# The down bias and the sums over experts from kept scores split into a high and a low part

## The edit

The kept scores are written a second time, to a tile `RT2` of fp32r: the high part on partitions 0 to 63, the rest (score minus high part) on partitions 64 to 127. VectorE makes both after the scaling of chunk 0. The down bias is loaded to both halves of the partitions, into the not yet used buffer of the broadcast scores; ScalarE writes its high part (`bdown_hi`, both halves), and GpSimd its low part (`bdown_lo`, 64 partitions, in the place of the router weights), before the weights' low part of chunk 2. The sums take `RT2` against two columns of ones, from chunk 27 instead of 25, and VectorE reads them after the scaling of chunk 7 instead of chunk 5. The bias product of each accumulator is then two fp32r matmuls: `bdown_hi` on 128 rows, `bdown_lo` on 64. TensorE waits for VectorE's read of the sums only before the last accumulator, whose bank held them.

```diff
@@ -1642,9 +1642,15 @@
         RT = sb("RT", [E, T])
         fs_dram = nc.dram_tensor("fs_scratch", (E, T), F32, kind="Internal").ap()
         fnorm = sb("fnorm", [P, NT])
-        bdown = sb("bdown", [E, D])
+
+        RT2 = sb("RT2", [P, T], F32R)
+        bdown_hi = sb("bdown_hi", [P, D], F32R)
+
+        bdown_lo = [w[0:E].rearrange("p c e -> p (c e)") for w in (ffx.wr_hi, ffx.wr_lo)]
 
         scores = sb("scores", [P, 2, T])
+
+        bdown = scores[:, 0, 0:D]
         d_raw = sb("d_raw", [P, 2, D])
         gated = sem("gated")
         EARLY = 8
@@ -1693,6 +1699,7 @@
         sort_x, sort_y = buf_c[:, 0:HT], buf_c[:, HT:T]
         small = sb("small", [P, 16, 8])
         ones = sb("ones", [P, P])
+        ones_r = sb("ones_r", [P, 2], F32R)
         rowcount = sb("rowcount", [P, E])
         psU = ctx.enter_context(nc.psum_tensor("ff_psU", [P, T], F32))
         psG = ctx.enter_context(nc.psum_tensor("ff_psG", [P, T], F32))
@@ -1709,6 +1716,9 @@
 
         small_in = sem("small_in")
         ones_done = sem("ones_done")
+        bdhi_done = sem("bdhi_done")
+        bdlo_done = sem("bdlo_done")
+        rtlo_done = sem("rtlo_done")
         up_done = sem("up_done")
         gate_done = sem("gate_done")
         silu_done = sem("silu_done")
@@ -1757,7 +1767,8 @@
 
             for dst, src in ((br, "router_bias"), (bup, "up_bias"), (bgate, "gate_bias"), (diag, "diag"), (tq_of, "tq_of")):
                 sp.dma_start(dst[:], w[src]).then_inc(small_in, 16)
-            sp.dma_start(bdown[:], w["down_bias"]).then_inc(small_in, 16)
+            for half in range(2):
+                sp.dma_start(bdown[half * E:(half + 1) * E, :], w["down_bias"]).then_inc(small_in, 16)
             for s in range(2):
                 sp.dma_start(d_raw[:, s], w["down"][s]).then_inc(d_in[s], 16)
             with sp.Fori(1, KEPT // 2 + 1) as pair:
@@ -1769,6 +1780,8 @@
             sp.wait_ge(kept_ready, 1)
             sp.dma_start(fs_dram, RT[:]).then_inc(fs_stored, 16)
             sp.wait_ge(fs_stored, 16)
+            sp.wait_ge(bdhi_done, 1)
+            sp.wait_ge(bdlo_done, DC)
             load_scores(sp, 0, 0)
             load_scores(sp, 1, 1)
             for c in range(KEPT + 2, NC):
@@ -1829,7 +1842,7 @@
 
             ffx.ln.roots(act, 1, slice(NT - ffx.NQ, NT))
             ffx.hi_part(act, LAST, psX)
-            act.wait_ge(small_in, 96)
+            act.wait_ge(small_in, 112)
             act.wait_ge(logits_done, 1)
             nc.scalar.activation(buf_a[0:E, :], psR[0:E, :], ACT.Identity, bias=br[:]).then_inc(logits_saved, 1)
             split(1, 1)
@@ -1839,6 +1852,7 @@
 
             split(2, 0)
             gates(1)
+            nc.scalar.activation(bdown_hi[:], bdown, ACT.Copy).then_inc(bdhi_done, 1)
             with act.Fori(1, (NC - 2) // 2) as pair:
                 c = 2 * pair
                 split(c + 1, 1)
@@ -1862,12 +1876,19 @@
         @block.gpsimd
         def _(pool):
             nc.gpsimd.memset(ones[:], 1.0).then_inc(ones_done, 1)
+            nc.gpsimd.memset(ones_r[:].bitcast(F32), 1.0).then_inc(ones_done, 1)
 
             def split(c, s):
                 pool.wait_ge(whi_done, c + 1)
                 nc.gpsimd.tensor_tensor(w_lo[:, s], w_raw[:, s], w_hi[:, s].bitcast(F32), ALU.subtract).then_inc(wlo_done, 1)
 
             split(1, 1)
+            pool.wait_ge(bdhi_done, 1)
+            pool.wait_ge(logits_done, 1)
+            for d in range(DC):
+                own = slice(d * P, (d + 1) * P)
+                nc.gpsimd.tensor_tensor(bdown_lo[d], bdown[0:E, own], bdown_hi[0:E, own].bitcast(F32), ALU.subtract
+                                        ).then_inc(bdlo_done, 1)
             with pool.Fori(1, NC // 2) as pair:
                 c = 2 * pair
                 split(c, 0)
@@ -1964,22 +1985,27 @@
             run(SPREAD_MAX + 1, SUM - 1)
             hidden(SUM - 1, 0)
 
-            pe.wait_ge(kept_ready, 1)
             for c in range(SUM, NC):
 
-                for t in range(2 * (c - SUM), min(2 * (c - SUM) + 2, NT)):
-                    last = nc.tensor.matmul(psD[:, 2 * t:2 * t + 2], RT[:, t * P:(t + 1) * P], ones[0:E, 0:2],
+                if c == SUM + 2:
+                    pe.wait_ge(ones_done, 2)
+                    pe.wait_ge(rtlo_done, 1)
+                for t in range(max(0, 2 * (c - SUM - 2)), max(0, min(2 * (c - SUM - 2) + 2, NT))):
+                    last = nc.tensor.matmul(psD[:, 2 * t:2 * t + 2], RT2[:, t * P:(t + 1) * P], ones_r[:],
                                             start=True, stop=True)
                     if t == NT - 1:
                         last.then_inc(fsum_done, 1)
                 hidden(c, c % 2)
 
-            pe.wait_ge(small_in, 96)
-            pe.wait_ge(fsum_read, 1)
+            pe.wait_ge(bdhi_done, 1)
+            pe.wait_ge(bdlo_done, DC)
             for d in range(DC):
                 for h in range(TH):
-                    nc.tensor.matmul(psOut[d][h], bdown[:, d * P:(d + 1) * P], RT[:, h * BANK:(h + 1) * BANK],
-                                     start=True, stop=False)
+                    if psOut[d][h] is psOut[1][1]:
+                        pe.wait_ge(fsum_read, 1)
+                    own = slice(h * BANK, (h + 1) * BANK)
+                    nc.tensor.matmul(psOut[d][h], bdown_hi[:, d * P:(d + 1) * P], RT2[:, own], start=True, stop=False)
+                    nc.tensor.matmul(psOut[d][h], bdown_lo[d], RT2[0:E, own], start=False, stop=False)
 
             def ready(c):
                 pe.wait_ge(dlo_done, c + 1)
@@ -2063,7 +2089,7 @@
             ffx.lo_part(dve, LAST, psX)
 
 
-            dve.wait_ge(small_in, 96)
+            dve.wait_ge(small_in, 112)
             product()
             dve.wait_ge(logits_turned, 1)
             logits = psL[:].rearrange("p (t e) -> p t e", e=E)
@@ -2235,7 +2261,11 @@
             for c in range(EARLY):
                 product()
                 scale(dve, c, c % 2)
-                if c == EARLY - 3:
+                if c == 0:
+                    nc.vector.tensor_copy(RT2[0:E, :], RT[:]).then_inc(step, tick())
+                    dve.wait_ge(step, steps[0])
+                    nc.vector.tensor_tensor(RT2[E:P, :], RT[:], RT2[0:E, :].bitcast(F32), ALU.subtract).then_inc(rtlo_done, 1)
+                if c == EARLY - 1:
                     dve.wait_ge(fsum_done, 1)
                     nc.vector.tensor_scalar(small[:, 0, 0:NT], psD[:, 0:2 * NT:2], 1e-6, None, ALU.add).then_inc(fsum_read, 1)
                     dve.wait_ge(fsum_read, 1)
```

## The program it belongs to

```python
router_scores = softmax(xt @ Wr + br)                 # (T, E)
fs = kept(router_scores)                              # zero where a score is not kept
fs = fs / (fs.sum(axis=-1, keepdims=True) + 1e-06)
up = einsum('td,edh->teh', xt, Wup) + bup
gate = einsum('td,edh->teh', xt, Wgate) + bgate
h = silu(up) * gate * fs[:, :, None]
out = einsum('teh,ehd->td', h, Wdown) + fs @ bdown
```

## Where the time went without the edit

| what | value |
| --- | --- |
| time, median of 3 runs (lowest to highest) | 644.46 us (643.78 to 645.15) |
| the profiled execution: its own time, its span | 645.85 us, 643.8 us |
| TensorE (PE) busy over the span | 618.5 us, 96% |
| VectorE (DVE), ScalarE (ACT), GpSimd (POOL) busy | 468.2, 336.0, 262.8 us |
| PE busy in each 20 us stretch from 380 to 480 us | 20.00 us |
| granted TensorE clock over the span | 0.998 of full speed |
| the sums over experts (L1971), fp32, 64 rows | 16 matmul records of 248 ns, first at 497.8 us, last at 517.4 us |
| the down bias (L1981), fp32, 64 rows | 8 matmul records of 589 ns, first at 540.9 us |
| high part of 128x256 weights on ACT (L1824) | 418 ns mean |
| read of the sums (L2240) and reciprocal (L2242) on DVE | at 531.46 us, 0.16 us; at 531.65 us, 0.20 us |
| fp32r matmuls of 512 columns in a row | one starts every 0.23 us |

### Profiler output for the unedited kernel

How to read it: one execution, slowest core, us unless ns; L and a number is a source line. 1 busy time by engine, 2 the same in 40 slices (tenths; PEclk the granted TensorE clock), 3 DMA queues, 4 the chain that set the end, 5 groups by cost and what they waited for, 6 DMA issues and landing times. The chain is left out here.

```text
span 643.8 us, 10999 instructions
## 1 busy us (share of the span) xinstructions
PE 618.5 (96%) x3738; PEld 502.5 (78%) x3738; DVE 468.2 (73%) x770; ACT 336.0 (52%) x544; POOL 262.8 (41%) x189
## 2 busy tenths in 40 slices
PE   8989999999999898999988999999999999999997
PEld 6669989998988897777755788887887776777785
DVE  5877786576696777876666598878887345888855
ACT  3477667648775773877764623332232223454552
POOL 3489859968985461100001222122221321343430
PEclk9999999999999999999999999999999999999999
DMA  8766747765753540000001211111112443676622
GB/s 263 249 224 249 265 161 258 254 242 195 249 216 127 187 164 15 24 2 2 1 3 25 66 34 49 49 49 50 33 50 68 150 142 102 211 232 218 228 60 73
DMA packets 33464, 84.31 MB, mean 131 GB/s; under 512 B 5136, under 2 KB 12880, under 8 KB 33424
## 3 DMA queue, kind: packets, MB, share of 16 engines
q1 hardware_dynamic: 33424, 83.78, 38.6%
HBM read 82.45 MB, written 1.31 MB: 130 GB/s over the span
## 5 line engine op out<-in xcount | busy, mean ns | idle before, releaser
L963 POOL TENSOR_TENSOR xa_probs<-xa_probs,xa_mask 128x512 f32<-128x512 f32 x64 | 92.6, 1469 | 38.5 <-ACT xa_probs L673 35.0
L1868 POOL TENSOR_TENSOR fx_w_lo<-fx_w_raw,fx_w_hi 128x512 fp32r<-128x512 f32 x31 | 42.8, 1382 | 141.3 <-ACT fx_w_hi L1813 141.3
L2053 DVE SCALAR_TENSOR_TENSOR ff_G<-ff_psG,ff_bgate,ff_G 128x1024 f32<-128x1024 f32 x32 | 41.1, 1283 | 47.9 <-PE ff_psG L1906 33.1
L1817 ACT ACTIVATE ff_G<-ff_psU,ff_bup 128x1024 f32 (+1 forms) x32 | 35.7, 1116 | 65.3 <-PE ff_psU L1906 65.2
L801 DVE TENSOR_TENSOR xa_pT_lo<-xa_psP,xa_pT_hi 128x512 fp32r<-128x512 f32 x64 | 41.1, 683 | 36.5 <-ACT xa_pT_hi L681 36.4
L968 POOL TENSOR_TENSOR xa_vals_lo<-xa_vals_raw,xa_vals_hi 128x1024 fp32r<-128x1024 f32 x24 | 63.1, 2631 | 5.8 <-ACT xa_vals_hi L663 5.8
L1878 POOL TENSOR_TENSOR ff_d_lo<-ff_d_raw,ff_d_hi 128x256 fp32r<-128x256 f32 x32 | 34.4, 1077 | 65.7 <-ACT ff_d_hi L1824 65.7
L681 ACT ACTIVATE xa_pT_hi<-xa_psP 128x512 fp32r<-128x512 f32 x64 | 34.7, 596 | 46.2 <-PE xa_psP L1025 46.2
L2059 DVE TENSOR_TENSOR ff_h_lo<-ff_G,ff_h_hi 128x1024 fp32r<-128x1024 f32 x32 | 41.6, 1302 | 19.3 <-ACT ff_h_hi L1827 17.4
L1813 ACT ACTIVATE fx_w_hi<-fx_w_raw 128x512 fp32r<-128x512 f32 x31 | 19.6, 632 | 54.0 <-PE ff_psG L1906 35.9
L794 DVE TENSOR_TENSOR split_lo<-xa_keysT_raw,split_hi 128x1024 fp32r<-128x1024 f32 (+1 forms) x30 | 44.6, 1494 | 4.3 <-ACT split_hi L657 2.1
(11 more groups left out here) (384 smaller groups left out, 1569.5 us busy)
## 6 DMA issues: line engine op xcount, KB each, us to landing
xa_mask<-in_mask SPq DMA_DIRECT2D x32, 512.0 KB, 4.2
xa_vals_raw<-in_ctx_ SPq DMA_DIRECT2D x32, 512.0 KB, 3.6
ff_scores<-fs_scratch SPq DMA_DIRECT2D x64, 256.0 KB, 3.3
xa_keysT_raw<-in_ctxT SPq DMA_DIRECT2D x30, 512.0 KB, 3.5
fx_w_raw<-in_up_gate SPq DMA_DIRECT2D x32, 256.0 KB, 2.6
ff_d_raw<-in_down SPq DMA_DIRECT2D x32, 128.0 KB, 2.9
X<-in_x SPq DMA_DIRECT2D x4, 256.0 KB, 7.0
xa_vals_raw<-in_ctxT SPq DMA_DIRECT2D x2, 512.0 KB, 7.6
```

Source lines behind the costliest of these rows:

```text
L963: nc.gpsimd.tensor_tensor(probs[:, j % 2, q, :], probs[:, j % 2, q, :], mask[:, j % 2, q, :], ALU.mult).then_inc(masked, 1)
L1868: nc.gpsimd.tensor_tensor(w_lo[:, s], w_raw[:, s], w_hi[:, s].bitcast(F32), ALU.subtract).then_inc(wlo_done, 1)
L2053: nc.vector.scalar_tensor_tensor(row(c), psG[:], bgate[:, c:c + 1], row(c), ALU.add, ALU.mult).then_inc(gated, 1)
```

## Measured

The edit hardly moved the run time (+0.34%).

The changed kernel took 646.41 us (median of 12 runs, 644.29 to 649.26), the kernel before 645.01 us (12 runs, 643.44 to 646.99). The ratio is 1.0034, 95% interval 1.0019 to 1.0049: slower by 0.34%, which is 2.2 us on 645 us. It is not the quotient of the two medians, which lie 1.4 us apart; the means (646.9 and 645.0 us) lie 2.0 us apart. The profiled execution of the changed kernel took 646.21 us, with a span of 644.4 us. The changed kernel also spreads more: 5.0 us from lowest to highest, against 3.6 us. In seven of its executions the mean granted clock was 0.993 to 0.996, and they took 647.9 us on average; in the other five it was 0.998 or 0.999, and they took 645.6 us.

What follows compares the result with a forecast made beforehand. TensorE was taken to bound the feed-forward, busy from 380 to 480 us. A 2.1 us stall less 1.5 us at the sums and 0.4 us at the bias gave about +0.2 us on 644.46: 644.6 us, range 643.0 to 646.2.

Steps and rivals of the forecast that it cites:

- the stall ahead of chunk 2: Feed-forward start: GpSimd's bias low parts wait for ScalarE's high part, so TensorE starts chunk 2 near 368.5, 2.1 us later.
- The stall's length: Before chunk 2: 366.4 for ScalarE's high part, then two low parts up to 0.46 us each and 1.29 us of weights.
- no later idle time of TensorE before the sums would give it back: After chunk 2: TensorE never idles before the sums, so nothing downstream gives the 2.1 us back.
- Four groups save about 1.5 us: Sums over experts: each group falls from 0.6 us to about 0.25 us with two fp32r matmuls, saving about 1.5 us.
- the forecast's 1.9 us: Savings on TensorE taken together: 1.5 us at the four groups of sums and 0.4 us at the bias block.
- The forecast's case for the slower side: Small fp32r matmuls save nothing and TensorE resumes late after the sums' wait, leaving the stall alone: 646.5 us; slower had 0.19.
- The bias term: Bias block before the down products: they start near 544.1 instead of 544.52, held by VectorE's read, saving 0.4 us.
- VectorE's read would hold the last pair: End of bias block: VectorE reads the sums after scaling chunk 7, so TensorE's last pair starts only at 543.6.
- VectorE's extra work: Feed-forward start: VectorE's 2.4 us for the two halves of the scores fall in its idle time.

## Looking back

### Why the prediction was wrong

The forecast was 644.6 us, 0.2 us above the time before, with 643.0 to 646.2 as its range: a stall of 2.1 us paid for by 1.5 us at the sums and 0.4 us at the bias products. Measured were 646.41 us against 645.01 us, a ratio of 1.0034 (1.0019 to 1.0049), which is 2.2 us slower.

**The main cause is the stall ahead of chunk 2.** GpSimd was given the two low parts of the down bias before the low part of chunk 2's weights, and they had to wait for ScalarE's high part. With only this preparation added to the kernel before, and sums and bias left in fp32, the ratio was 1.0034 (1.0024 to 1.0044), all of the measured loss. With the two low parts moved behind the weights of chunk 3 and all else as changed, it was 0.9999 (0.9986 to 1.0012). The forecast had this stall; what it had wrong is the sum around it: a term for the clock was missing, and the savings set against the stall did not come.

**The stall's length was right.** The forecast had chunk 2 start 2.1 us late, worked out from the end of ScalarE's SiLU and the lengths of four instructions; it started 2.17 us late. That no later idle time of TensorE before the sums would give it back was right too.

**What the stall does to the clock was missing.** Behind the 2.02 us of idle, TensorE's granted clock was 0.50 (1.2 GHz) for some 3 us, and the `up` half of chunk 2 took 4.42 us instead of 2.89 us. With eight unused matmuls in the gap the clock stayed at 1.00 and the half took 2.91 us. The profiled executions of all three kernels with the gap open show the fall, but the mean clocks say that it is not in every execution: among nine with the stall alone, the four of lower mean clock took 648.4 us on average and the other five 646.9 us. In the changed kernel itself seven executions of lower clock took 647.9 us on average and the other five 645.6 us, which is only 0.6 us above the kernel before. Four of the seven have 0.993 or 0.994, as had the one profile with two falls, so some may hold a second fall; that is not shown. Filling the gap moved the ratio from 1.0034 to 1.0022, about 0.8 us, and that is the estimate here for the missing term. The Trainium skill's page "TensorE: Matmul & The Clock Gate", in "What's actually happening", has a gate whose default is throttled and which activity releases, with 1.2 and 2.4 GHz as the two states. The trace agrees: 0.50 and 1.00 were granted for whole microseconds, and the values between stand only where a stretch holds a transition.

**The step that failed is the saving, counted in full against the stall.** The forecast took 1.5 us at the sums and 0.4 us at the bias off the time. "Four groups save about 1.5 us" is true of TensorE's stream: each group now costs 0.13 us instead of 0.62 us. The median time does not show it. With the stall taken out, the cheaper sums and bias together brought 0.1 us (ratio 0.9999, with 0.8 us to either side), and with VectorE's read of the sums one chunk sooner besides, 0.6 us (0.999, 0.998 to 0.9999). With seven of the eight sums left out of the kernel before, 2.1 us less work brought 0.7 us (ratio 0.9989, 0.998 to 0.9999).

Part of this is seen in a trace. In that last kernel's profiled execution TensorE waited 0.67 us for chunk 26's weights, where a group of sums had stood before, and the down stage's waits for its own weights and hidden values rose from 0.6 to 1.8 us; 1.44 of the 2.1 us were left at the end of the feed-forward. The rest stays open. With the stall taken out, the profiled execution kept the whole saving: from the feed-forward's first matmul to its last transposes it took 1.86 us less than before, as the forecast's 1.9 us wanted, and yet the median of twelve did not fall. Two stretches that the change does not touch differ between executions by as much. The down stage lasted 94.1 to 95.0 us in six profiled executions with a full clock there and 97.1 us in a seventh, in which TensorE waited 2.6 us for that stage's weights and hidden values. And from the last transposes to the end, with the stores of the output, it took 4.4 us in six and 5.5 and 6.1 us in two (5.5 us with the read one chunk sooner, whose feed-forward was 2.18 us shorter). That such executions are what keeps the saving from the median is not shown.

The forecast's case for the slower side, 646.5 us for the stall alone, agrees with the measured 646.41 us by luck. It wanted fp32r matmuls that save nothing, which they do not, and it had no fall of the clock.

**The bias term was mis-sized as well.** The forecast was 0.4 us, from eight matmuls at 0.23 us held up by VectorE's read of the sums. They start 0.43 us apart, and the stretch from the last projection to the first down product shrank by 0.12 us. The read came when it was forecast: the last pair starts 3.22 us after the last projection pair, forecast were 3.3 us. The pair then takes 0.85 us and not 0.5 us. With three high parts (128 rows) in a row and then three low parts (64 rows), the high parts started 0.23 us apart and the one change of rows added 0.19 us; in the last pair, where rows change each time, the steps were still 0.44 and 0.42 us. The Trainium skill's page "TensorEngine Tiling (Array Packing)", under "Key Properties", says that a change of the tiling mode drains TensorE; by that, alternating 128-row and 64-row products pay each time, and the trace agrees with that price; a drain itself is not in its records. That VectorE's read would hold the last pair was right, and grouping therefore gained nothing: the wait took what the block gave.

**VectorE's extra work was free, as forecast.** Making the two halves took 1.9 us (0.68 and 1.22 us), and its next instruction still sat idle for 0.96 us waiting for ScalarE.

What stays open: where the saving goes in the executions that were not profiled, as said above. The mean clock does not tell. With the low parts moved it was 0.996 or 0.997 in six of twelve executions, which the kernel before never shows, but these six took 644.6 us on average and the other six 645.0 us. Where it fell there was not seen. With the read one chunk sooner, so that TensorE no longer waits for it, only two of twelve had so low a clock; a fall behind that wait is a candidate that was not tested by itself.

### What to carry to other kernels

Before an engine is given a small preparation, look at what stands behind it in its program order and when the bound engine needs that; two instructions of 0.46 us cost 2.2 us here only because they waited for another engine ahead of an urgent one, and two places later they cost nothing measurable. A gap in front of TensorE is to be priced with the matmuls that follow it at the lower clock. Work taken from TensorE is worth only what the next waits for weights or buffers leave of it, so follow the saving up to the end before adding it to a sum, and in more than one execution: here one profile kept 1.86 us that the median of twelve did not have.

### What the runs showed of the hardware that had not been expected

- An idle time of 2.0 us in a stream that was otherwise full was followed by a fall of the granted clock to 0.50 for about 3 us, in all three profiled executions that had it; the fall began about 1 us or less after TensorE had resumed. With the bias products in rows of three, a block with small gaps and a wait of 1.00 us was followed by the same fall, in one execution.
- The down stage, the same code each time, lasted 94.1 to 95.0 us in six profiled executions with a full clock there and 97.1 us in a seventh, with 2.6 us of TensorE's waits for weights and hidden values.
- A matmul of 512 columns costs 0.43 us instead of 0.23 us where its number of rows (128 or 64) differs from that of the matmul before it: with fp32r operands, as much as a record of the fp32 product on 64 rows had cost before.
